# Column tiles of 32 and 64 in the matmuls of a two-layer attention kernel

**Trace summary.** How to read it: one execution, slowest core, us unless ns; L and a number is a source line. 1 busy time by engine, 2 the same in 40 slices (tenths; PEclk the granted TensorE clock), 3 DMA queues, 4 the chain that set the end, 5 groups by cost and what they waited for, 6 DMA issues and landing times. The chain is left out here.

```text
span 4290.7 us, 59366 instructions
## 1 busy us (share of the span) xinstructions
PE 3633.3 (85%) x19241; PEld 2042.8 (48%) x19241; DVE 2510.6 (59%) x6732; ACT 1932.9 (45%) x4521; POOL 1495.8 (35%) x1807
## 2 busy tenths in 40 slices
PE   7378779987899879998799978998899988998787
PEld 2245444554446534465445544465444644455433
DVE  6754757366663667446573666536674575736652
ACT  5123435545254444554355542544445543545433
POOL 4133441254323451234422543234512444235311
PEclk8589899999899989997999988999899988999888
DMA  6210230002300231002300023002310023001120
GB/s 233 70 33 13 58 104 14 13 27 56 92 16 22 53 81 42 14 12 60 102 14 24 21 55 87 15 22 53 88 34 15 12 60 102 14 24 30 46 65 6
DMA packets 230687, 203.85 MB, mean 48 GB/s; under 512 B 11457, under 2 KB 212417, under 8 KB 230346
## 3 DMA queue, kind: packets, MB, share of 16 engines
q1 hardware_dynamic: 226338, 190.51, 15.9%
q0 software_dynamic: 3328, 8.39, 0.7%
q10 hardware_dynamic: 720, 1.15, 0.1%
HBM read 121.73 MB, written 77.69 MB: 46 GB/s over the span
## 5 line engine op out<-in xcount | busy, mean ns | idle before, releaser
L2330 ACT ACTIVATE arena<-pb 128x512 f32<-128x512 f32 (+3 forms) x1536 | 671.5, 491 | 342.6 <-PE pb L1565 337.5
L2410 POOL TENSOR_TENSOR arena<-arena,small 128x512 f32<-128x512 f32 x256 | 288.0, 1127 | 463.4 <-DVE small L1740 462.0
L2159 ACT ACTIVATE arena<-arena,small 128x256 f32<-128x256 f32 x512 | 256.0, 500 | 394.9 <-DVE small L1723 388.3
L2574 POOL TENSOR_SCALAR_AFFINE_SELECT arena<-arena 128x256 f32<-128x256 f32 x512 | 220.5, 433 | 544.7 <-ACT arena L2330 542.6
L1582 PE MATMUL pb<-arena,v 128*17 128x512 f32 (+3 forms) x3072 | 365.7, 506 | 32.9 <-POOL arena L2574 24.1
L2014 DVE TENSOR_REDUCE arena<-pb 128x1 f32<-128x512 f32 x512 | 329.8, 682 | 90.6 <-PE pb L1540 89.7
L1565 PE MATMUL pb<-arena 98*128 98x512 bf16 (+3 forms) x1152 | 355.3, 343 | 9.4 <-ACT arena L2330 5.7
L1723 DVE CUSTOM_DVE_ANT_0 arena<-pb,wmask 128x256 f32<-128x256 f32 x512 | 195.8, 419 | 218.5 <-PE pb L1282 218.3
L1282 PE MATMUL pb<-arena 128*128 128x256 f32 x1024 | 283.0, 401 | 5.4 <-issue 4.0
L1259 PE MATMUL pb<-hTf,wqkv 128*128 128x512 f32 (+1 forms) x640 | 245.8, 536 | 22.6 <-DVE hTf L1692 10.8
L1660 PE MATMUL pb<-xh,w1T 128*128 128x512 f32 x512 | 251.8, 640 | 9.7 <-DVE xh L1880 8.6
(11 more groups left out here) (354 smaller groups left out, 7588.8 us busy)
## 6 DMA issues: line engine op xcount, KB each, us to landing
arena<-split_q SPq DMA_DIRECT2D x64, 384.0 KB, 4.3
arena<-split_k SPq DMA_DIRECT2D x24, 768.0 KB, 7.1
split_q<-arena SPq DMA_DIRECT2D x64, 192.0 KB, 2.3
split_q<-arena SPq DMA_DIRECT2D x96, 128.0 KB, 2.0
split_k<-arena SPq DMA_DIRECT2D x64, 192.0 KB, 2.4
split_k<-arena SPq DMA_DIRECT2D x96, 128.0 KB, 2.1
arena<-split_k SPq DMA_DIRECT2D x24, 384.0 KB, 5.7
xn<-h_d SPq DMA_DIRECT2D x8, 1024.0 KB
```

The costliest lines, as they stand in the source:

```text
L2159: ins = s.activation(pm[n % 3][:, j], sm[n % 2][:, j], ACT.Exp, bias=nmx[:, 2 * sl + j:2 * sl + j + 1], scale=-1.0, accum_out=sml[:, 2 * s ...
L2330: s.activation(pp[pn % 4][:, h % 2, 0:w_], bank[n % 3][:, 0:w_], ACT.Exp).then_inc(a_exp1, 1)
L2410: g.tensor_tensor(pm[n % 3], pm[n % 3], rcl[:, 2 * sl:2 * sl + 2].unsqueeze(2).broadcast_to([P, 2, 2 * P]), ALU.mult).then_inc(p_norm0, 1)
L2574: g.affine_select(out=p2, in_=p2, pattern=[[0, 2], [1, P]], compare_op=ALU.is_ge, fill=0.0, base=0, channel_multiplier=-1).then_inc(p_tri, 1)
```

**Starting point.**

| | us |
|---|---|
| median of 3 runs | 4298.13 (4295.33 to 4300.64) |
| span of the profiled execution | 4290.7 |
| PE, matmuls busy | 3633.3 (85%), 19241 instructions |
| PEld, weight loads busy | 2042.8 (48%), 19241 instructions |
| DVE (VectorE) busy | 2510.6 (59%) |
| ACT (ScalarE) busy | 1932.9 (45%) |
| POOL (GpSimd) busy | 1495.8 (35%) |

**Task.**

```python
# layer 0, local ("light"): 8 heads of 64
sim = jnp.einsum('bhwid,bhwjd->bhwij', bq, bk)
...
out = jnp.einsum('bhwij,bhwjd->bhwid', attn, bv)
...
return out @ out_w
# layer 0, routed rows ("heavy"): 256 queries, 256 keys and one null key
sim = jnp.einsum('bhid,bhjd->bhij', q, k) * dh ** (-0.5)
attn = jax.nn.softmax(sim, axis=-1)
out = jnp.einsum('bhij,bhjd->bhid', attn, v)
...
# layer 1, causal: 16 heads of 16
scores = scale * jnp.einsum('bhqd,bhkd->bhqk', q, k)
mask = jnp.tril(jnp.ones((S, S), dtype=bool))
scores = jnp.where(mask, scores, -jnp.inf)
attn = jax.nn.softmax(scores, axis=-1)
out = jnp.einsum('bhqk,bhkd->bhqd', attn, v)
```

**Patch.** Every matmul of local attention and of the chains is cut into instructions of at most 64 weight columns, every one of routed rows' and causal attention into at most 32; each writes its own partitions of the same bank, and all take the same moving operand. Transposes, the causal attention's output projection (L1644) and the MLP of layer 1 (L1660, L1673) stay at 128 columns. The other matmuls of the chains, `project` and `heavy` are wrapped in the same way as those shown.

```diff
+                def tiled(op, wide, out, lhsT, rhs, **kw):
+                    wide = min(wide, out.shape[0])
+                    for r in range(0, out.shape[0], wide):
+                        mm = op(out[r:r + wide], lhsT[:, r:r + wide], rhs, **kw)
+                    return mm
...
-                                mm = t.matmul(bank[bk][:, 0:hi - lo], wqkv[:, k, col0:col0 + P], hT[:, k, lo:hi],
+                                mm = tiled(t.matmul, 64, bank[bk][:, 0:hi - lo], wqkv[:, k, col0:col0 + P], hT[:, k, lo:hi],
...
-                            mm = t.matmul(bank[bk][:, j * 2 * P:(j + 1) * 2 * P], qt[:, p_, j, i * P:(i + 1) * P], kt[:, p_, i * P:i * P + 2 * P],
+                            mm = tiled(t.matmul, 64, bank[bk][:, j * 2 * P:(j + 1) * 2 * P], qt[:, p_, j, i * P:(i + 1) * P], kt[:, p_, i * P:i * P + 2 * P],
...
-                            t.matmul(ob, vh[:, c, h, :], pth[n % 2][:, c], start=c == 0, stop=False, skip_group_check=True)
+                            tiled(t.matmul, 32, ob, vh[:, c, h, :], pth[n % 2][:, c], start=c == 0, stop=False, skip_group_check=True)
...
-                            mm = t.matmul(bank[bk], L.hT2[:, k, i * P:(i + 1) * P], wqk1[:, k, :], start=k == 0, stop=k == KD - 1)
+                            mm = tiled(t.matmul, 64, bank[bk], L.hT2[:, k, i * P:(i + 1) * P], wqk1[:, k, :], start=k == 0, stop=k == KD - 1)
...
+                        def tiles(out, q0, keys, **kw):
+                            for r in range(0, P, 32):
+                                mm = t.matmul(out[r:r + 32], qh[:, q0 + r:q0 + r + 32], keys, **kw)
+                            return mm
+
                         if kind == "D":
-                            t.matmul(bank[bk], identb[:, :], cmask[:, :].unsqueeze(1).broadcast_to([P, TH, P]), start=True, stop=True)
+                            for r in range(0, P, 32):
+                                t.matmul(bank[bk][r:r + 32], identb[:, r:r + 32], cmask[:, :].unsqueeze(1).broadcast_to([P, TH, P]), start=True, stop=True)
                             for i in range(TH):
-                                mm = t.matmul(bank[bk][:, i * P:(i + 1) * P], qh[:, i * P:(i + 1) * P], kh_[:, k0 + i * P:k0 + (i + 1) * P],
-                                              start=False, stop=True, skip_group_check=True)
+                                mm = tiles(bank[bk][:, i * P:(i + 1) * P], i * P, kh_[:, k0 + i * P:k0 + (i + 1) * P],
+                                           start=False, stop=True, skip_group_check=True)
                         elif kind == "A":
...
+                            tiles(bank[bk][:, 0:P], P, kh_[:, k0:k0 + P], start=True, stop=True)
+                            mm = tiles(bank[bk][:, P:4 * P], 3 * P, kh_[:, k0:k0 + 3 * P], start=True, stop=True)
...
-                        t.matmul(bank[bk][:, 0:w_], ka[slot(c, g)][0:KA, h, kt_ * P:(kt_ + 1) * P], qa[slot(c, g)][0:KA, h, q0:NH],
-                                 start=True, stop=True).then_inc(t_s1, 1)
+                        for r in range(0, P, 32):
+                            mm = t.matmul(bank[bk][r:r + 32, 0:w_], ka[slot(c, g)][0:KA, h, kt_ * P + r:kt_ * P + r + 32], qa[slot(c, g)][0:KA, h, q0:NH],
+                                          start=True, stop=True)
+                        mm.then_inc(t_s1, 1)
```

More of the change, by code:

```diff
@@ L1254, in light @@
                             if kind == "v":
-                                mm = t.matmul(bank[bk], hT[:, k, (c * TH + m) * P:(c * TH + m + 1) * P], wqkv[:, k, 2 * HD:3 * HD],
+                                mm = tiled(t.matmul, 64, bank[bk], hT[:, k, (c * TH + m) * P:(c * TH + m + 1) * P], wqkv[:, k, 2 * HD:3 * HD],
                                               start=k == 0, stop=k == KD - 1)
@@ L1304, in weigh @@
                             for j in range(2):
-                                mm = t.matmul(bank[ob][j * DH:(j + 1) * DH, p_ * P:(p_ + 1) * P], vt[:, i + blk, 2 * p_ + j, :], pt[n % 2][:, 2 * j + blk],
+                                mm = tiled(t.matmul, 64, bank[ob][j * DH:(j + 1) * DH, p_ * P:(p_ + 1) * P], vt[:, i + blk, 2 * p_ + j, :], pt[n % 2][:, 2 * j + blk],
                                               start=blk == 0, stop=blk == 1, skip_group_check=True)
@@ L1312, in project @@
                         for j in range(4):
-                            mm = t.matmul(bank[ob][:, 0:D], onT[:, j], wlo[:, j, :], start=j == 0, stop=j == 3)
+                            mm = tiled(t.matmul, 64, bank[ob][:, 0:D], onT[:, j], wlo[:, j, :], start=j == 0, stop=j == 3)
                         mm.then_inc(t_o0, 1)
@@ L1358, in heavy @@
                         for k in range(KD):
-                            mm = t.matmul(bank[bk], nT[:, src, k, half_ * P:(half_ + 1) * P], w_[:, k, :], start=k == 0, stop=k == KD - 1)
+                            mm = tiled(t.matmul, 32, bank[bk], nT[:, src, k, half_ * P:(half_ + 1) * P], w_[:, k, :], start=k == 0, stop=k == KD - 1)
                         mm.then_inc(t_hp, 1)
@@ L1372, in head_scores @@
                             t.wait_ge(*w)
-                        t.matmul(bank[7][:, 0:NQ + 1], qz[:, h // 2, h % 2, half_ * P:(half_ + 1) * P], kh[:, h // 2, :], start=True, stop=True).then_inc(t_hs, 1)
+                        tiled(t.matmul, 32, bank[7][:, 0:NQ + 1], qz[:, h // 2, h % 2, half_ * P:(half_ + 1) * P], kh[:, h // 2, :], start=True, stop=True).then_inc(t_hs, 1)
                         left[7] = [(a_hexp, 16 * b + n + 1)]
@@ L1392, in head_weigh @@
                         for c in range(2):
-                            t.matmul(ob, vh[:, c, h, :], pth[n % 2][:, c], start=c == 0, stop=False, skip_group_check=True)
-                        t.matmul(ob, nullv[0:1, h, :], pth[n % 2][0:1, 2], start=False, stop=True, skip_group_check=True).then_inc(t_hpv, 1)
+                            tiled(t.matmul, 32, ob, vh[:, c, h, :], pth[n % 2][:, c], start=c == 0, stop=False, skip_group_check=True)
+                        tiled(t.matmul, 32, ob, nullv[0:1, h, :], pth[n % 2][0:1, 2], start=False, stop=True, skip_group_check=True).then_inc(t_hpv, 1)
                         if h % 2:
@@ L1402, in head_project @@
                         for c in range(4):
-                            mm = t.matmul(bank[6][:, 0:D], otT[:, c], who[:, c, :], start=c == 0, stop=c == 3)
+                            mm = tiled(t.matmul, 32, bank[6][:, 0:D], otT[:, c], who[:, c, :], start=c == 0, stop=c == 3)
                         mm.then_inc(t_ho, 1)
@@ L1458, in chain @@
                     for k in range(KD):
-                        mm = t.matmul(bank[bk][:, 0:2 * P], win[:, k, :], L.hT2[:, k], start=k == 0, stop=k == KD - 1)
+                        mm = tiled(t.matmul, 64, bank[bk][:, 0:2 * P], win[:, k, :], L.hT2[:, k], start=k == 0, stop=k == KD - 1)
                     mm.then_inc(t_chain[j], 1)
@@ L1469, in chain @@
                     for i in range(2):
-                        mm = t.matmul(bank[bk][:, i * D:(i + 1) * D], L.gT[:, i * P:(i + 1) * P], wfo[:, :], start=True, stop=True)
+                        mm = tiled(t.matmul, 64, bank[bk][:, i * D:(i + 1) * D], L.gT[:, i * P:(i + 1) * P], wfo[:, :], start=True, stop=True)
                     mm.then_inc(t_chain[j], 1)
@@ L1493, in chain @@
                         for k in range(KD):
-                            mm = t.matmul(bank[bk][:, i * D:(i + 1) * D], L.hT2[:, k, i * P:(i + 1) * P], wv1[:, k, :], start=k == 0, stop=k == KD - 1)
+                            mm = tiled(t.matmul, 64, bank[bk][:, i * D:(i + 1) * D], L.hT2[:, k, i * P:(i + 1) * P], wv1[:, k, :], start=k == 0, stop=k == KD - 1)
                     mm.then_inc(t_chain[j], 1)
@@ L1527, in fill @@
                         t.wait_ge(slot_in[slot(c, g)], group_loaded(b, c, g))
+                        def tiles(out, q0, keys, **kw):
+                            for r in range(0, P, 32):
+                                mm = t.matmul(out[r:r + 32], qh[:, q0 + r:q0 + r + 32], keys, **kw)
+                            return mm
                         if kind == "D":
-                            t.matmul(bank[bk], identb[:, :], cmask[:, :].unsqueeze(1).broadcast_to([P, TH, P]), start=True, stop=True)
+                            for r in range(0, P, 32):
+                                t.matmul(bank[bk][r:r + 32], identb[:, r:r + 32], cmask[:, :].unsqueeze(1).broadcast_to([P, TH, P]), start=True, stop=True)
                             for i in range(TH):
-                                mm = t.matmul(bank[bk][:, i * P:(i + 1) * P], qh[:, i * P:(i + 1) * P], kh_[:, k0 + i * P:k0 + (i + 1) * P],
-                                              start=False, stop=True, skip_group_check=True)
+                                mm = tiles(bank[bk][:, i * P:(i + 1) * P], i * P, kh_[:, k0 + i * P:k0 + (i + 1) * P],
+                                           start=False, stop=True, skip_group_check=True)
                         elif kind == "A":
```

(9 more changed lines are left out.)

**After the run.** The edit hardly moved the run time (-0.18%).

The changed kernel takes 4284.88 us (median of 20 runs, 4279.44 to 4291.46) against 4293.34 us before (20 runs, 4282.25 to 4300.64). The ratio is 0.9982, 95% interval 0.9975 to 0.9988: 0.18% faster, 8.5 us, where 40 us slower was forecast. The mean granted clock is 0.915 after and 0.914 before, so the clock does not explain the difference.

The account below looks back on a forecast made before the run. The prediction took TensorE, busy 85% of the span, to bound the kernel where the change acts. It summed -73 us saved, +75 us narrow instructions and +38 us new shape changes to +40 us: 4338 us, range 4225 to 4440 us.

Parts of the forecast that it names:

- tiles side by side stream as fast as one wide matmul: Product with V: eight instructions take 0.98 us, four full-width ones 1.78 us, so cutting into column tiles neither saves nor costs streaming time.
- narrow instructions would cost 30 to 40 ns each, 75 us in all: Diagonal fills, 67 to 108 us over 256, plus some 30 us for other 128-column fills and scores; 75 us counted.
- strongest way to the other side: Narrow tiles issue at 14 ns and new shape changes hide in idle time, leaving 73 us saved, 4225 us; faster 0.33.
- 73 us would be saved by 384 key steps of 0.19 us: Causal attention: shape changes around each product with V, 0.10 us going in and 0.09 us out, fall away.
- new changes would cost 38 us, at 25 pairs a batch element: 128-column MLP beside fills or local attention, chains at 64 meeting attention at 32, and transposes: 0.19 us a pair.
- Local attention, forecast to gain nothing: Local attention gains none from its tiles, since its transposes stay at 128 columns.

**Why the prediction was wrong.**

**The main cause of the outcome.** TensorE lost time where successive matmuls differed in tile shape (at most 32, at most 64, or 128 weight columns), and the change traded one set of such places for another. In the second half's causal attention, where TensorE was busy 97% of the time, changes of shape fell from 715 to 244 over eight batch elements and the stretch from 785.3 to 748.7 us. Where layer 1's MLP, left at 128 columns, alternates with the now tiled fills and with local attention's scores, changes rose from none to 96 and 54 and the stretches by 12.8 and 8.6 us. With the MLP tiled in those places alone, both went back (161.7 us for 162.2 before the change, 117.4 for 116.9), and the kernel took 4259.33 us, 0.9923 of the kernel before. With the matmuls of causal and routed rows' attention at 64 columns, so that each product with V (17 columns) again changes shape and routed rows' transposes (128) do so too, the second half had 782 changes and took 801.8 us, and the kernel 1.0137. The count of instructions does not explain this: the faster of the two has 100390, the changed kernel 95398 and the slower 75174. The Trainium skill, "TensorEngine Tiling (Array Packing)", section Tiling Modes, says that changing the tiling mode, as against the tile, drains TensorE; the trace agrees: with the shape kept, the product with V starts without a gap and takes 0.86 us for 0.98.

**That tiles side by side stream as fast as one wide matmul** held. Four 32-column tiles of a 512-column bf16 fill pass in 0.22 us, as one instruction of 128 columns did.

**That narrow instructions would cost 30 to 40 ns each, 75 us in all, is the step that failed.** It turned the sign. The sixteen 128-column instructions of a diagonal fill take 0.22 to 0.23 us, 14 ns each, as long as four wide ones, so the term came to nothing. The forecast had taken an upper bound, 66 ns, from the busy time of a short f32 group, which contains the group's latency tail; from start to start such a group took 0.35 us for eight instructions with the change of shape behind it, and 0.22 us, 28 ns each, without. The 14 ns were in the forecast's own strongest way to the other side, given too little weight; the other half of that way, that the new changes of shape would hide in idle time, did not come true. The Trainium skill, "TensorE: Matmul & The Clock Gate", section "Wait — 56ns, not 53.3ns?", states of back-to-back matmuls that start to start never drops below about 25 ns; here, with instructions going to four column tiles in turn, the measured mean is 14 ns, and the measurement decides. Without this term the forecast's sum would have been -73 + 38 = -35 us. The measured time lies inside the wide range that was given, 53 us below the point forecast and on the other side of the kernel before.

**That 73 us would be saved by 384 key steps of 0.19 us** was half right. A key step is one product with V, and the price of its pair of changes, into the product and out of it, was 0.22 us in the trace. In the second half it was saved: about 61 us over 256 key steps, 0.24 us a step, of which the transposes took 25 us back. The first half's 128 steps gave nothing (433.3 to 434.9 us), although changes of shape fell from 288 to 173. Summed from start to start without idle time, the products with V took 24 us less there and all other matmuls 18 us more, and TensorE's idle time rose by 7.2 us, waiting for GpSimd's masks and VectorE's maxima. With the chains there at 32 as well, changes were 104 and the time 431.7 us. The forecast took for both halves what three groups of instructions in the second half had shown, that nothing waits; in the first half TensorE was busy 89% of the time (386.2 of 433.3). More changes do cost there: with 64-column chains among 128-column scores, 369 changes, it took 445.4 us.

**That new changes would cost 38 us, at 25 pairs a batch element,** was too little. The stretches that lost time lost 12.8, 8.6, 4.1 and 2.7 us, 28.2 in all, and routed rows' transposes inside the second half's attention, left at 128 columns, cost about 25 more: the scores ahead and the three transposes took 1.02 us from start to start for 0.76, in 98 places. That is 53 us. A pair cost 0.25 us between f32 at 128 and bf16 at 32, about as much around the transposes, and 0.36 us between f32 at 128 and f32 at 64, above the 0.19 us assumed. Outside causal attention changes rose by 539 in eight batch elements, some 34 pairs each, but those in local attention cost nothing that the stretches show.

**Local attention, forecast to gain nothing,** gained a little: its first half took 452.3 us for 456.8 although it has more changes. With 128 columns there it took 455.2 us. Part of this seems to be work moved and not saved: the MLP stretch ahead of it is 8.6 us longer, ScalarE does 5.1 us more of its work in it (111.3 us for 106.2) and has 5.2 us less left in local attention (192.0 for 197.2), where TensorE's idle time falls from 32.1 to 24.5 us. With 128 columns that MLP stretch is 116.9 us, ScalarE has 197.2 us left, and TensorE's idle time is 31.1 us. No run separates this from a gain by the tiles themselves. In sum, -36.6 + 28.2 - 4.5 and small terms of 0.8 give -12.1 us over these stretches; the two profiled executions differ by 13.1 us and the medians by 8.5 us.

**What to carry to other kernels.**

Count the places where successive matmuls change their tile shape, and give instructions that alternate on TensorE the same shape even where their own size would not ask for it; cutting a wide matmul into column tiles cost nothing measurable where shapes then agreed, but for one place: the first matmuls of the MLP ran 13 us longer, and why is open. Tile both partners of an alternation or neither, and expect a gain only in stretches that TensorE itself sets. A busy time per instruction of a short group holds its tail and its surroundings; read a rate from start to start in a long group.

**What the runs showed of the hardware that was not expected.**

Sixteen bf16 instructions of 32 weight and 128 moving columns, taking the four column tiles in turn, pass in 0.22 us. In the trace of the changed kernel the four of one round start 1 to 5 ns apart, and the next round 44 to 50 ns later.

A shape change was dearer with f32 on both sides. Timeline of PE before, where the second half's MLP alternates with local attention's scores:

```profile
2311.26 3.60 PE L1660 MATMUL pb<-xh,w1T 128*128 128x512 f32 x8
2314.69 1.03 PE L1282 MATMUL pb<-arena 128*128 128x256 f32 x4
2315.55 3.60 PE L1660 MATMUL pb<-xh,w1T 128*128 128x512 f32 x8
```

And after, with the scores at 64 columns:

```profile
2309.47 3.70 PE L1673 MATMUL pb<-xh,w1T 128*128 128x512 f32 x8
2313.10 1.08 PE L1223 MATMUL pb<-arena 128*64 128x256 f32 x8
2314.12 3.70 PE L1673 MATMUL pb<-xh,w1T 128*128 128x512 f32 x8
```

From start to start the MLP's eight took 3.43 us and then 3.63, the scores 0.86 and then 1.02: 0.36 us a pair, against 0.22 us around the product with V. The number of columns does not seem to be the reason: with fills of 64 in place of 32 columns, in bf16, the first half's MLP alternating with them took 175.3 us for 175.0. Why the type would matter is open.

With the first matmuls of the first half's MLP cut to 32 columns, they ran 13 us longer in eight batch elements, all of it idle time of TensorE, while the same matmuls at 128 columns did not. In one such stretch the windows show the DMA engines' busy share at 1.08, the same as before, and the clock no lower (0.88 for 0.81). In the last batch element, where GpSimd is busy 0.3 us and not 9.4 and the DMA share is 1.02, TensorE was idle for 0.1 us alone: the delay came only where GpSimd works beside these matmuls. That instructions came late in these stretches would fit, but no run tells it from other causes.
